# First-image weight preparation: unit 5 of the transformed convolution weights made first, low halves of units 0 and 1 ahead of the far units, high halves ahead of the first PSUM copies

**Profiler page.** One profiled execution on the slowest core, in us unless ns is written; L12 is line 12 of the kernel. 1 busy time (PEld: TensorE's weight loads), 2 busy tenths in 40 slices (PEclk: granted clock), 3 DMA queues, 4 the chain that ended last, 5 costly groups with the idle time before them and its releaser, 6 DMA issues. The chain is left out here.

```text
span 998.2 us, 18592 instructions
## 1 busy us (share of the span) xinstructions
PE 954.1 (96%) x5572; PEld 850.5 (85%) x5572; DVE 789.8 (79%) x1594; ACT 613.8 (61%) x1252; POOL 357.6 (36%) x334
## 2 busy tenths in 40 slices
PE   4988999999999999999999999999999999999877
PEld 3876989889898988989898898989889898988766
DVE  6775978878787887978788797878879787898862
ACT  2565765757466675746667574666757466677432
POOL 3625244351523425152342515234251523431101
PEclk9997999999999999999999999999999999999989
DMA  5100663745566363656737465673746567357663
GB/s 97 22 1 1 191 180 117 190 130 189 137 197 181 116 189 123 192 137 196 182 116 189 123 192 137 196 182 116 189 123 192 137 195 181 118 169 222 193 208 95
DMA packets 170305, 150.71 MB, mean 151 GB/s; under 512 B 71584, under 2 KB 154016, under 8 KB 170272
## 3 DMA queue, kind: packets, MB, share of 16 engines
q1 hardware_dynamic: 169424, 149.90, 52.5%
q10 hardware_dynamic: 848, 0.39, 0.2%
HBM read 75.82 MB, written 74.45 MB: 151 GB/s over the span
## 5 line engine op out<-in xcount | busy, mean ns | idle before, releaser
L688 PE MATMUL work<-et,vv_t 128*128 128x256 f32 x1024 | 233.2, 381 | 0.0
L688 PEld LDWEIGHTS work<-et,vv_t 128*128 128x128 f32 x1024 | 192.1, 190 | 26.2
L1422 POOL TENSOR_TENSOR g_lo<-u,g_hi 128x512 fp32r<-128x512 f32 x60 | 76.4, 1284 | 303.0 <-ACT g_hi L987 303.0
L521 PE MATMUL work<-t_lo,wc_hi 128*128 128x256 f32 x576 | 170.3, 296 | 9.3 <-DVE wc_lo L1667 7.2
L1851 DVE STREAM_TRANSPOSE et<-e_by_keys 128x1024 f32<-128x1024 f32 x126 | 155.5, 1235 | 9.5 <-DMA e_by_keys<-e_blocks 8.8
L523 PE MATMUL work<-t_hi,wc_hi 128*128 128x256 f32 x576 | 162.8, 283 | 0.0
L522 PE MATMUL work<-t_hi,wc_lo 128*128 128x256 f32 x576 | 162.4, 282 | 0.0
L521 PEld LDWEIGHTS work<-t_lo,wc_hi 128*128 128x128 f32 x576 | 109.7, 190 | 11.4 <-issue 7.8
L522 PEld LDWEIGHTS work<-t_hi,wc_lo 128*128 128x128 f32 x576 | 109.9, 191 | 0.7
L523 PEld LDWEIGHTS work<-t_hi,wc_hi 128*128 128x128 f32 x576 | 109.3, 190 | 0.0
L1073 ACT ACTIVATE e<-ps_t,nm 128x1024 f32<-128x1024 f32 x63 | 70.2, 1114 | 47.3 <-DVE et L1851 36.1
(11 more groups left out here) (185 smaller groups left out, 2288.9 us busy)
## 6 DMA issues: line engine op xcount, KB each, us to landing
e_blocks<-e SPq DMA_DIRECT2D x126, 512.0 KB, 3.2
e_by_keys<-e_blocks SPq DMA_DIRECT2D x126, 512.0 KB, 4.5
x_in<-in_x SPq DMA_DIRECT2D x64, 128.0 KB, 5.1
out<-r_tok SPq DMA_DIRECT2D x32, 256.0 KB, 3.6
w_up_t<-in_L_conv_w_up SPq DMA_DIRECT2D x1, 384.0 KB, 4.3
const<-in_const ACTq DMA_DIRECT2D x1, 166.0 KB, 5.1
y<-in_L_conv_w_up ACTq DMA_DIRECT2D x1, 128.0 KB, 5.0
y<-in_L_conv_w_qkv SPq DMA_DIRECT2D x1, 128.0 KB, 4.5
```

The lines of the kernel that those rows point to most:

```text
L521: te.matmul(dst, wh, xl, start=first, stop=False)
L688: mm = te.matmul(bank("pv", j, n)[:, 0:256], vv_t[:, kt, :], et[:, kt, pixels_], start=kt == 0, stop=kt == TILES - 1)
L1422: return pool.tensor_tensor(dst, full, hi, ALU.subtract)
```

**Old kernel.**

| quantity | value |
|---|---|
| median time of 3 runs | 1000.25 us (999.46 to 1000.75) |
| profiled execution, its own time | 1000.03 us |
| span of its trace | 998.2 us |
| TensorE matmul busy | 954.1 us (96%) |
| TensorE weight load busy | 850.5 us (85%) |
| VectorE busy | 789.8 us (79%) |
| ScalarE busy | 613.8 us (61%) |
| GpSimd busy | 357.6 us (36%) |

**Computes.**

```python
# layer 0
x = transpose(h)                                      # channels first
perceived = depthwise_conv3x3(x, w_perc) + b_perc     # 384 channels, three per input channel
hid = gelu(w_up1 @ perceived + b_up1)                 # 256 channels
h_new = x + w_up2 @ hid + b_up2
y = h_new + local_attention_3x3(h_new, w_qkv, b_qkv)  # 3x3 window, softmax
# layer 1
xn = group_norm(y) * gamma + beta                     # 8 groups
q, k, v = xn @ Wq + bq, xn @ Wk + bk, xn @ Wv + bv
out = xn + (softmax(q @ k.T / sqrt(128)) @ v) @ Wp + bp
```

**Modification.** ScalarE makes the high half of unit 5 first, before the first split of image 0, and copies the first product (`take(0, 0, 1)`) only after the high halves of units 2 and 3 instead of before them. VectorE makes the first near sum and the low half of unit 5 before it waits for the second fold, then the rest of the near units, the image transform `transform_two(0)`, and the low halves of units 0 and 1; the far units follow these instead of preceding them. `x_turn(1, 0)` moves behind the low half of unit 3. `MADE` maps a unit to its place in the new order, so that the waits count rightly, and `first_sum` orders the split near step. No operation is added or dropped.

```diff
--- before.py
+++ after.py
@@ -26,6 +26,7 @@
 EPS = 1e-3
 SCALE = float(C) ** -0.5
 MASKED = -1e30
+MADE = (5, 0, 1, 2, 3, 4)
 CONST_W = 128 + WIN + 128
 
 
@@ -276,7 +277,7 @@
             count(name, 1, 16) for name in ("ident_loaded", "taps_loaded", "cols_loaded", "up1_loaded", "const_loaded", "loads"))
         unit_ready = count("unit_ready", 4)
         diag_ready, fold_ready = count("diag_ready", 2), count("fold_ready", 2)
-        bv_spread = count("bv_spread", 1)
+        bv_spread, first_sum = count("bv_spread", 1), count("first_sum", 1)
         first_ready, chunk_ready, wc_hi_ready, wc_lo_ready = (
             count("first_ready", 3), count("chunk_ready", 3), count("wc_hi_ready", NT), count("wc_lo_ready", NT))
         made, zeroed, cleared, scaled = count("made", 1), count("zeroed", 1), count("cleared", 1), count("scaled", 1)
@@ -527,7 +528,7 @@
                 te.wait_ge(*t_lo_ready.after(n, k // 2))
                 te.wait_ge(*bank_free("conv", k, n))
                 if is_first(n):
-                    te.wait_ge(*wc_lo_ready.after(0, k))
+                    te.wait_ge(*wc_lo_ready.after(0, MADE.index(k)))
                 for m in range(2):
                     dst = bank("conv", k, n)[:, m * 256:(m + 1) * 256]
                     for dx in range(3):
@@ -1141,17 +1142,17 @@
                 row_2_first()
                 w1_hi_part()
                 scale_biases()
+                wc_hi_unit(5)
                 t_hi_part(0, 0)
                 wc_hi_unit(0)
                 wc_hi_unit(1)
-                take(0, 0, 1)
                 t_hi_part(0, 1)
                 wc_hi_unit(2)
                 wc_hi_unit(3)
+                take(0, 0, 1)
                 wc_hi_unit(4)
                 t_hi_part(0, 2)
                 take(0, 2, 3)
-                wc_hi_unit(5)
                 t_hi_part(1, 0)
                 w_vp_part()
                 gelu(0, 0)
@@ -1647,11 +1648,14 @@
                     dve.scalar_tensor_tensor(acc, w_up1_t[:, 2, :], wperc[:, 2, 2, dx:dx + 1], acc,
                                              ALU.mult, ALU.add).then_inc(chunk_ready.handle, 1)
 
-            def near_units():
+            def near_first():
                 dve.wait_ge(*fold_ready.after(0, 0))
                 dve.wait_ge(*chunk_ready.after(0, 2))
-                step(dve.tensor_tensor(units[0], folded[0], tap_row_2, ALU.add))
+                dve.tensor_tensor(units[0], folded[0], tap_row_2, ALU.add).then_inc(first_sum.handle, 1)
+
+            def near_units():
                 dve.wait_ge(*fold_ready.after(0, 1))
+                dve.wait_ge(*first_sum.after(0, 0))
                 step(dve.tensor_tensor(units[1], units[0], folded[1], ALU.subtract))
                 dve.tensor_tensor(units[0], units[0], folded[1], ALU.add).then_inc(unit_ready.handle, 2)
 
@@ -1663,7 +1667,7 @@
                 dve.scalar_tensor_tensor(units[2], folded[1], 2.0, units[2], ALU.mult, ALU.add).then_inc(unit_ready.handle, 2)
 
             def wc_lo_unit(k):
-                dve.wait_ge(*wc_hi_ready.after(0, k))
+                dve.wait_ge(*wc_hi_ready.after(0, MADE.index(k)))
                 dve.scalar_tensor_tensor(wc_lo[:, k], units[k], WINO_SCALE[k], wc_hi[:, k].bitcast(F32),
                                          ALU.mult, ALU.subtract) \
                    .then_inc(wc_lo_ready.handle, 1)
@@ -1874,22 +1878,23 @@
                 x_turn(0, 1)
                 row_2_rest()
                 transform_even(0)
+                near_first()
+                wc_lo_unit(5)
                 near_units()
+                transform_two(0)
+                wc_lo_unit(0)
+                wc_lo_unit(1)
                 far_units()
-                wc_lo_unit(0)
-                transform_two(0)
-                x_turn(1, 0)
-                wc_lo_unit(1)
                 transform_ends(0)
                 wc_lo_unit(2)
                 wc_lo_unit(3)
+                x_turn(1, 0)
                 wc_lo_unit(4)
                 x_turn(1, 1)
                 spread_bv()
                 transform_even(1)
                 sum_and_difference(0, 1, 2, 1)
                 sum_and_difference(0, 3, 0, 3)
-                wc_lo_unit(5)
                 combine(0, 2, 4.0, 0, 3)
                 combine(0, 1, 2.0, 3, 3)
                 combine_own(0, 0, -3.0, 2, 4)
```

**Effect.** About level: a run takes 0.34% less time than it did.

The changed kernel takes 996.3 us in the median (994.1 to 999.06), the kernel before in the same comparison 999.47 us (997.68 to 1000.86): 3.2 us less, a ratio of 0.9966 with a 95% interval of 0.9958 to 0.9974. The profiled execution took 994.26 us with a span of 992.4 us; it is the second fastest of the fifteen.

What follows compares the result with a forecast made beforehand. TensorE waits for weights in the first 43 us, and the loop behind is bound by TensorE. Shifts of 1.9, 3.1 and 3.0 us along the fill, plus unit 5's freed pass, were together taken as 3.2 us off: 997.0 us, between 995.5 and 999.3.

Steps and rivals of the forecast that it cites:

- The shift reaches the end nearly whole: The loop behind the fill is bound by TensorE, so a shift at about 42 us should reach the end nearly whole.
- The first convolution 1.9 us sooner: In the fill, the low half of unit 0 starts near 20.0 us, TensorE's first convolution near 21.1 instead of 23.06 us.
- Units 0 and 1 take TensorE 6.5 us, so the third convolution comes 3.1 us sooner: In the fill, units 0 and 1 end near 27.6 us with low 2 ready; the third convolution began at 30.74 us before.
- Image 1 comes 3.0 us sooner, by GpSimd's 10.1 us of work: Image 1's second turn starts near 29.2 instead of 32.25 us; GpSimd's 10.1 us from there to its convolution stay unchanged.
- Unit 5 made early in a wait frees a later pass: On VectorE, unit 5 made early in a wait frees one more pass before image 0's products are combined; about 0.95 us.
- The way to the other side: TensorE's granted clock from 75 to 100 us falls from 0.7 to 0.5, costing over 5 us, near 1003 us; slower: 0.04.

**Why the prediction was right, and where its steps were not.**

The forecast was 997.0 us, 3.2 us under the 1000.25 us known then; measured were 996.3 us, 3.2 us under 999.47 us. The main cause is the one that was forecast: TensorE gets the convolution weights of the first image sooner, and the lead lasts to the end. With TensorE's clock held up between 68 and 92 us in both kernels, so that the lower clock there can't play a part, they were 3.4 us apart (996.1 and 992.7 us). One reason is shown by itself: ScalarE no longer stands waiting to copy the first convolution product before it makes the high halves of units 2 and 3. Moving that one copy in the kernel before took it from 999.5 to 996.9 us (ratio 0.9975, 0.9963 to 0.9987); the rest of the change without it gave 998.3 us (0.9989, 0.9974 to 1.0005). How much of the gain is the copy's is not settled: these intervals overlap, and when extra matmuls made both kernels' first convolutions start equally late, at the full clock, 1.4 us were left between them.

- The shift reaches the end nearly whole: right. In the two kernels with the clock held up, the first convolution of image 1 began 2.46 us sooner with the change and the last projection 2.50 us sooner.
- The first convolution 1.9 us sooner: mis-sized, it came 1.0 us sooner counted from the start of the second fold, the last step that the change can't touch. The pair of VectorE's transform passes (`transform_two`), put ahead of the low half of unit 0, was priced at 1 us from a place where GpSimd was idle. In its new place beside a GpSimd pass it took 2.16 us, one pass 1634 instead of about 650 ns; moved behind the low halves of units 0 and 1 it took 1.10 us again.
- Units 0 and 1 take TensorE 6.5 us, so the third convolution comes 3.1 us sooner: mis-sized. The 6.5 us held a part at the full clock, since the clock rose at about 27.5 us. Begun sooner, more of the 36 matmuls run at the lower clock, 7.0 us in the profile after. The third convolution came 1.7 us sooner there, counted from the second fold, and 3.05 us in an execution whose clock was back at 1.00 by 26 us. The wait of 1.15 us ahead of it is gone, as forecast.
- Image 1 comes 3.0 us sooner, by GpSimd's 10.1 us of work: 2.0 and 2.8 us in two traces, and the path was another at its end. In the profile after, GpSimd was done at 39.87 us, and the convolution began at 41.07 us, after 0.87 us of waiting for VectorE to read a product, which frees the bank.
- Unit 5 made early in a wait frees a later pass: it brought nothing. With unit 5 made last again the changed kernel took 996.65 us. VectorE waits 0.41 and 1.02 us for TensorE where the pass was, and the early pass stretches GpSimd's addition from 0.73 to 1.55 us. That pushes GpSimd's next work into VectorE's transform passes: with unit 5 last these took 1.56 us, and the first convolution came 8.51 us behind the second fold instead of 9.11.
- The way to the other side, a longer time at the lower clock between 75 and 100 us: it did not show, the traced execution had 0.93 between 68 and 92 us against 0.72 before. The clock there does cost 3.4 to 3.6 us, but alike in both kernels, measured by holding it up in each (999.5 to 996.1 us and 996.3 to 992.7 us).

So the mechanism was right and the terms of the sum were too large for the profiled execution, 2.0 us instead of 3.0 at image 1. That the median still gave the forecast 3.2 us to the tenth is luck: its interval is 2.6 to 4.2 us, which holds the traced 2.8 us and not the 2.0. How often the first convolutions leave the lower clock early, and with it how much of the gain is the clock under them, was not settled.

**What to carry to other kernels.**

On an engine with a fixed order, look for an instruction that waits for a late engine and stands ahead of work that the same late engine needs next: moving one such copy alone took 2.6 us off, clear of the noise, while the rest of the change without it took off 1.1 us, which can't be told from nothing. Line two traces up at an event that the change can't touch before subtracting, since here the loads and folds alone shift a whole fill by 0.7 us, and two spans differed by 5.8 us where the medians differed by 3.2. Price a pass by a row in which the same neighbours run beside it.

**What the runs showed of the hardware.**

TensorE's granted clock was 0.50 between 22 and 26 us in the profile after, the lower of its two levels, 1.2 GHz, after the engine had stood idle for 5.06 us; with matmuls put into that gap it was 1.00 throughout. A shorter wait was enough later: in the trace of before it was 1.00 until 71.2 us and 0.50 from 72.4 us, behind a wait of 2.05 us. 47 matmuls at four places between 68 and 92 us held it at 1.00 there and took 3.4 us off the kernel. The Trainium skill, "TensorE: Matmul & The Clock Gate", section "What's actually happening", says that the reduced clock is the default and activity lifts it. The traces agree: the 18 matmuls of the first fold, behind 7 us without work, took 5.5 to 6.4 us and the same 18 of the second fold 4.05 us. In the trace of before there are 3 or 4 matmuls per us until 10.5 us and 6 after, although the profile gives a granted clock of 1.00 for both. The same section of the Trainium skill says that the window in which activity is watched runs free of the kernel's start. The traces are in line with that. Between 26 and 30 us the changed kernel had 0.67 in one execution and 1.00 in another whose work is the same up to there. And the wait behind which the kernel before lost its full clock, 2.06 us long after the change, left the clock at 1.00 there until 79 us. The time of the changed kernel ranged from 994.1 to 999.06 us.

VectorE and GpSimd stretched one another. GpSimd's addition took 1553 ns beside the low half of unit 5, and 735 ns with that pass elsewhere. In the profile after:

```profile
15.56 1.55 POOL L1440 TENSOR_TENSOR t_f<-d 128x256 f32<-128x256 f32 x1
...
19.86 1.52 POOL L1423 TENSOR_TENSOR t_lo<-t_f,t_hi 128x512 fp32r<-128x512 f32 x1
```

The second of these took 1.27 us before the change and runs beside the pass of 1634 ns. The Trainium skill, "SBUF — State Buffer", section "Who interferes with whom", says that a VectorE instruction with two SBUF inputs contends with a GpSimd instruction that reads SBUF, and that the port pair they share is an exclusive lock. The traces agree in kind: the stretch of 0.82 us is near the 0.95 us of VectorE's pass, and the near sum just ahead, with one input in PSUM, left GpSimd's first addition at 0.74 us.
